# A transformer block on one core: order of the first work, and GpSimd in place of TensorE for the causal mask of the row maximum

### What does this kernel compute?

```
x = x + attention(layernorm(x))      # 16 heads of 8, rotary q and k, causal softmax
x = x + ffn(layernorm(x))            # r * (relu(k)^2 @ W_v.T), token shift
x = x + retention(layernorm(x))      # scores * 0.99^(i-j) for i >= j, no softmax
x = x + ffn(layernorm(x))
```

### What was edited?

It has these parts.

1. **Mask of the row maximum.** The mask matmuls of S0, S1 and S2 go, with `identb` and `future`. ACT copies both halves of `quad` to `sc` (`mcA*`, `mcB*`), POOL masks each half there with `affine_select` (`gmA*`, `gmB*`; 1024 elements for S0, 4 x 128 of the 1024 for S1 and S2), and DVE reduces both halves from `sc` (`mxA*`, `mxB*`). `quad` is free after ACT's second copy.
2. **E from masked k.** `Kp` and `Qblk` go. E uses `Kblk` and one plain copy `Qm` of the second transposition. E0 and E1 become eight matmuls of 256 columns in place of four of 512, E2 sixteen of 128 in place of eight of 256. `Kblk` now keeps the row of -1, so POOL clears the maximum's row in `rot` at the start of each `rotate`, and `turnQ` waits for that.
3. **First work.** `split_other_rows` moves from `apply_a(0)` to `rope_products(0)`; `mix_weights` to `apply_a(3)`, reading SBUF copies of the transposed weights that ACT makes in `norm_turn(1)`; `turn_weights` from `a_turn(0)` to `a_turn(1)`. The seven vectors are loaded by SP after x(7) and before `c_ret`. `VB` is cleared after `dev_a(3)`, not after `dev_a(0)`. DVE clears only the padding of `rot`. `f1_rk(0)`, not S0(0), waits for `mix_weights`. PE begins with 18 matmuls of 512 columns on ones, whose result is not used.
4. **New lists and banks.** `BANKS` and the order of all four engines' calls are replaced from end to end.

```diff
+WARM = 18
-        sc = sb("sc", [P, 2, 2 * 512])
+        sc = sb("sc", [P, 2, 2, 2 * 512])
@@ gpsimd
+            def clear_retention_values():
+                pool.memset(VB[:, :, :, :, :], 0.0).then_inc(cleared, 1)
@@ rotate
+                pool.memset(rot[:, i % 2, :, 0, :, HD], 0.0).then_inc(max_cleared, 1)
+            def hide_later_keys(i, k, half):
+                n = 3 * i + k
+                pool.wait_ge(scores_kept, 2 * n + half + 1)
+                scores = sc[:, n % 2, half, :].rearrange("p (h k) -> p h k", k=P if k == 0 else S)
+                diagonal = scores if k == 0 else scores[:, :, P:S]
+                pool.affine_select(out=diagonal, in_=diagonal, compare_op=ALU.is_ge, fill=-BIG, base=0,
+                                   pattern=[[0, 8 if k == 0 else 4], [-1, P]], channel_multiplier=1).then_inc(scores_masked, 1)
@@ scalar, keep_scores(i, k, half)
                 if n >= 2:
-                    act.wait_ge(scores_max, 2 * (n - 1))
-                act.activation(sc[:, n % 2, :], quad[:, 1024:2048], ACT.Copy).then_inc(scores_kept, 1)
+                    act.wait_ge(scores_max, 2 * (n - 2) + half + 1)
+                act.activation(sc[:, n % 2, half, :], quad[:, half * 1024:(half + 1) * 1024], ACT.Copy).then_inc(scores_kept, 1)
@@ vector
-            dve.memset(rot[:, :, :, :, :, :], 0.0).then_inc(rot_cleared, 1)
+            padding = rot[:, :, :, :, :, HD:PAD].rearrange("p m t w h c -> p (m t w h) c")
+            dve.memset(padding, 0.0).then_inc(rot_cleared, 1)
@@ row_max(i, k, half)
+                dve.wait_ge(scores_masked, 2 * n + half + 1)
+                src = sc[:, n % 2, half, :]
@@ tensor
-                        "S0": (scores_max, 6, 1), "S1": (scores_max, 6, 3), "S2": (scores_max, 6, 5),
+                        "S0": (scores_kept, 6, 2), "S1": (scores_kept, 6, 4), "S2": (scores_kept, 6, 6),
+            def warm_up():
+                pe.wait_ge(small_cleared, 4)
+                for n in range(WARM):
+                    pe.matmul(quad[:, 0:512], onesb[:, :], onesb[:, :].unsqueeze(1).to_broadcast([P, 4, P]), start=True, stop=True)
@@ S0
-                for g in range(NTILE):
-                    pe.matmul(quad[:, g * 512:(g + 1) * 512], identb, future, start=True, stop=False, skip_group_check=True)
@@ early_keys(i, s)
-                for g in range(NTILE):
-                    ins = pe.matmul(quad[:, g * 512:(g + 1) * 512].rearrange("p (n q) -> p n q", n=2), Kp[rows(g), i % 2, s, 0:P], Qblk[rows(g), i % 2, s, :, :],
-                                    start=True, stop=True, skip_group_check=True)
+                for n in range(2):
+                    for g in range(NTILE):
+                        ins = pe.matmul(quad[:, g * 512 + n * S:g * 512 + (n + 1) * S], Kblk[rows(g), i % 2, s, n, 0:P], Qm[rows(g), i % 2, s, :],
+                                        start=(n == 0), stop=True, skip_group_check=True)
@@ the lists of PE, before and after, their first calls
-            a_turn(0); a_qk(0); a_turn(1); a_v(0); a_qk(1); a_v(1); turnQ(0); turnK(0)
-            a_turn(2); turnQ(1); S0(0); turnK(1); a_turn(3); S1(0); a_qk(2); S2(0)
-            S0(1); turnQ2(0); a_v(2); S1(1); E0(0); a_turn(4); a_qk(3); E1(0)
+            a_turn(0); a_qk(0); a_v(0); a_turn(1); a_qk(1); a_v(1); turnQ(0); turnK(0)
+            S0(0); turnQ(1); a_turn(2); S1(0); turnK(1); S2(0); a_turn(3); S0(1)
+            a_qk(2); S1(1); turnQ2(0); a_v(2); S2(1); E0(0); turnQ(2); turnK(2)
@@ POOL's list, after, a stretch of images 2 to 5
+            gmB2(3); f1_sq(1); rm1(0); dev_a(7); dev_b(1); dev_f1(2); rotate(5); gmA0(4)
+            dev_f2(0); rm1(1); dev_b(2); gmA2(4); dev_r(1); gmB2(4); gmA0(5); f2_sq(0)
```

More of the change, by code:

```diff
@@ L252, in _ @@
                 load_x(i)
+            with nc.allow_non_contiguous_dma(reason="seven vectors onto partitions, once"):
+                for n, w in enumerate((f["mu_r"], f["mu_k"], b["bg"], b["gamma"], b["beta"], b["bq"], b["bk"])):
+                    sp.dma_start(vecs[:, n:n + 1], w.rearrange("(n o) -> n o", o=1)).then_inc(vecs_in, 16)
             sp.dma_start(cret[:, :], c["c_ret"]).then_inc(ret_in, 16)
@@ L375, in _ @@
                 act.dma_start(wf[:, n, :], w).then_inc(wf_in, 16)
-            def load_vectors():
-                with nc.allow_non_contiguous_dma(reason="seven vectors onto partitions, once"):
-                    for n, w in enumerate((f["mu_r"], f["mu_k"], b["bg"], b["gamma"], b["beta"], b["bq"], b["bk"])):
-                        act.dma_start(vecs[:, n:n + 1], w.rearrange("(n o) -> n o", o=1)).then_inc(vecs_in, 16)
             def norm_turn(i):
@@ L438, in q_block @@
                     act.wait_ge(st_full, 3 * (i - 1))
-                for n in range(2):
-                    ins = act.activation(Qblk[:, i % 2, :, n, :], psum("turnQ2", i)[:, :].rearrange("p (s q) -> p s q", s=2), ACT.Copy, scale=q_rows[:, n:n + 1])
-                ins.then_inc(Qblk_ready, 1)
+                act.activation(Qm[:, i % 2, :, :].rearrange("p s q -> p (s q)"), psum("turnQ2", i)[:, :], ACT.Copy).then_inc(Qm_ready, 1)
             def exponential(i, k):
@@ L850, in _ @@
[L850 to L852 removed]
+            stats_a(3); apply_a(3); mxA0(0); mxB0(0); stats_a(4); mxA1(0); mxB1(0); apply_a(4)
+            mxA2(0); mxB2(0); rope_products(2); mxA0(1); mxB0(1); mxA1(1); stats_a(5); mxB1(1)
@@ new lines, in _ @@
+            S0(0); turnQ(1); a_turn(2); S1(0); turnK(1); S2(0); a_turn(3); S0(1)
+            a_qk(2); S1(1); turnQ2(0); a_v(2); S2(1); E0(0); turnQ(2); turnK(2)
+            E1(0); a_turn(4); a_qk(3); E2(0); a_v(3); turnQ2(1); a_qk(4); S0(2)
+            turnQ(3); pv0(0); S1(2); pv1(0); pv2(0); S2(2); o_turn(0); turnK(3)
+            ctx_turn(0); E0(1); a_out(0); a_turn(5); E1(1); pv0(1); turnQ2(2); E2(1)
+            a_qk(5); pv1(1); E0(2); f1_turn(0); pv2(1); f1_rk(0); S0(3); o_turn(1)
+            f1_v(0); turnQ(4); ctx_turn(1); E1(2); a_out(1); pv0(2); E2(2); pv1(2)
@@ new lines, in _ @@
+            turnK(4); S1(3); a_v(4); b_turn(0); pv2(2); S2(3); o_turn(2); b_qk(0)
+            f1_turn(1); S0(4); ctx_turn(2); b_vg(0); turn_k(0); R0(0); f1_rk(1); turnQ2(3)
+            R1(0); b_kv(0); f1_v(1); a_out(2); E0(3); b_pv0(0); a_turn(6); E1(3)
+            b_pv1(0); b_turn(1); E2(3); b_qk(1); b_turn_o(0); turnK(5); S1(4); f1_turn(2)
+            b_vg(1); f1_rk(2); a_qk(6); turnQ(5); b_turn_n(0); R0(1); b_out(0); f1_v(2)
+            turn_k(1); a_v(5); b_kv(1); R1(1); pv0(3); pv1(3); b_pv0(1); pv2(3)
@@ new lines, in _ @@
+            S2(4); o_turn(3); f2_turn(0); b_turn(2); b_pv1(1); S0(5); b_turn_o(1); b_qk(2)
+            b_vg(2); f2_rk(0); R0(2); turn_k(2); a_turn(7); ctx_turn(3); f2_v(0); b_turn_n(1)
+            a_out(3); R1(2); a_qk(7); b_out(1); b_kv(2); S1(5); b_pv0(2); f1_turn(3)
+            b_pv1(2); turnQ2(4); f1_rk(3); f2_turn(1); S2(5); f2_rk(1); E0(4); f1_v(3)
+            turnQ(6); b_turn_o(2); E1(4); a_v(6); turnK(6); f2_v(1); E2(4); pv0(4)
+            pv1(4); b_turn(3); b_turn_n(2); S0(6); b_qk(3); pv2(4); S1(6); b_out(2)
```

389 lines of the change are left out of this document (187 added, 202 removed), and 12 rows, old and new, of the table BANKS.

### What does the profiler show before the change?

One profiled execution on the slowest core, in us unless ns is written; L12 is line 12 of the kernel. 1 busy time (PEld: TensorE's weight loads), 2 busy tenths in 40 slices (PEclk: granted clock), 3 DMA queues, 4 the chain that ended last, 5 costly groups with the idle time before them and its releaser, 6 DMA issues.

```text
span 312.7 us, 6687 instructions
## 1 busy us (share of the span) xinstructions
PE 254.2 (81%) x2547; PEld 166.3 (53%) x2547; DVE 200.9 (64%) x445; ACT 156.9 (50%) x235; POOL 112.4 (36%) x152
## 2 busy tenths in 40 slices
PE   0447678878999999998999889999898998688644
PEld 0235344435654666775666555865465766455523
DVE  7457864658098557988659757836736587656331
ACT  1016447749864784665544677556657442313210
POOL 7033004406550365035540162352245424430420
PEclk9999999999999999999999999999999999959977
DMA  5530000000000000000000000000000000000000
GB/s 169 143 118 1 2 0 0 3 0 3 2 0 2 2 1 2 2 0 20 0 2 20 0 2 2 13 6 19 0 4 2 0 2 0 19 2 19 0 19 17
DMA packets 7587, 4.83 MB, mean 15 GB/s; under 512 B 1522, under 2 KB 7300, under 8 KB 7556
## 3 DMA queue, kind: packets, MB, share of 16 engines
q1 hardware_dynamic: 5828, 4.08, 4.3%
q10 hardware_dynamic: 1728, 0.33, 0.5%
HBM read 3.36 MB, written 1.05 MB: 14 GB/s over the span
## 4 chain that ended last, share of the span: by engine, by line
PE 47%; issue 11%; ACT 9%; DVE 8%; POOL 5%; POOLq 0%; DVEq 0%; ACTq 0%
ACT P L448 5%; PE quad L1142 4%; PE quad L993 4%; PE quad L978 4%; PE small L1071 4%; PE small L1074 3%; PE small L1016 3%; PE small L1156 3%; DVE rot L663 3%; PE small L861 2%; DVE PR L789 2%; PE quad L1009 2%; PE quad L966 2%; PE small L1114 2%; PE quad L963 2%
## 5 line engine op out<-in xcount | busy, mean ns | idle before, releaser
L448 ACT ACTIVATE P<-quad 128x2048 f32<-128x2048 f32 x24 | 45.1, 1879 | 21.0 <-PE quad L993 14.3
L663 DVE TENSOR_REDUCE rot<-quad 128x4 f32<-128x1024 f32 (+1 forms) x24 | 29.3, 1221 | 19.6 <-PE quad L978 10.7
L333 POOL TENSOR_SCALAR_AFFINE_SELECT P<-P 128x1024 f32<-128x1024 f32 (+1 forms) x24 | 33.7, 1406 | 17.7 <-ACT P L448 17.7
L424 ACT ACTIVATE sc<-quad 128x1024 f32<-128x1024 f32 x24 | 24.6, 1023 | 26.0 <-PE quad L978 14.7
L663 DVE TENSOR_REDUCE rot<-sc 128x4 f32<-128x1024 f32 (+1 forms) x24 | 29.0, 1208 | 0.0
L340 POOL TENSOR_TENSOR f_ka<-f_kr 128x256 f32<-128x256 f32 x16 | 10.0, 630 | 35.9 <-ACT f_kr L483 35.9
L993 PE MATMUL quad<-Qblk,Kp 32*128 32x512 f32 x128 | 18.2, 637 | 5.0 <-DVE rot L663 2.5
L352 POOL TENSOR_SCALAR_AFFINE_SELECT PR<-PR 128x2048 f32<-128x2048 f32 x8 | 16.0, 2004 | 15.3 <-ACT PR L528 15.3
L789 DVE TENSOR_TENSOR PR<-quad,cret 128x2048 f32<-128x2048 f32 x8 | 18.3, 2288 | 4.3 <-PE quad L1142 4.3
L1142 PE MATMUL quad<-qH,qkS 32*128 32x512 f32 x128 | 18.2, 638 | 3.3 <-DVE PR L789 2.4
L286 POOL TENSOR_SCALAR norm_f_var<-norm_f_mv 128x2 f32<-128x2 f32 x16 | 3.6, 228 | 46.7 <-DVE norm_f_mv L576 46.7
(11 more groups left out here) (128 smaller groups left out, 555.5 us busy)
## 6 DMA issues: line engine op xcount, KB each, us to landing
x<-in_x SPq DMA_DIRECT2D x8, 128.0 KB, 3.0
out<-x SPq DMA_DIRECT2D x8, 128.0 KB, 1.8
cret<-in_c_ret SPq DMA_DIRECT2D x1, 896.0 KB, 6.4
rope<-in_c_rope SPq DMA_DIRECT2D x1, 512.0 KB, 3.6
first<-in_c_first SPq DMA_DIRECT2D x1, 66.0 KB, 2.9
wa<-in_a_Wq ACTq DMA_DIRECT2D x1, 64.0 KB, 2.7
wa<-in_a_Wk ACTq DMA_DIRECT2D x1, 64.0 KB, 3.1
PR<-in_f_W_r ACTq DMA_DIRECT2D x1, 64.0 KB, 2.4
```

What stands on the lines that cost most here:

```text
L333: pool.affine_select(out=weights, in_=weights, compare_op=ALU.is_ge, fill=0.0, base=0, pattern=[[0, 8 if k < 2 else 16], [1, P]], channel_ ...
L424: act.activation(sc[:, n % 2, :], quad[:, 1024:2048], ACT.Copy).then_inc(scores_kept, 1)
L448: act.activation(dst, quad[:, :], ACT.Exp, scale=SCALE).then_inc(exp_done, 1)
L663: dve.tensor_reduce(dst, src, AX_X, ALU.max).then_inc(scores_max, 1)
```

### How fast was the old version?

| | us |
|---|---|
| median of 3 runs | 315.44 (314.87 to 315.91) |
| the profiled execution, its own time | 314.42 |
| its span, first to last instruction | 312.7 |
| PE busy | 254.2 (81%), 2547 instructions |
| DVE busy | 200.9 (64%), 445 |
| ACT busy | 156.9 (50%), 235 |
| POOL busy | 112.4 (36%), 152 |
| chain that ended last: PE / issue / ACT / DVE / POOL | 47 / 11 / 9 / 8 / 5% |

### What was predicted before the run?

PE nearly bounds 88 to 240 us, the latency of quad's handover 28 to 88, small-step chains the end, and waits the start. -5.3 + 0.6 - 5.5 + 1.0 = -9.2 gives a 306.2 us median; range 298 to 317.

### Faster or slower?

Run time went down by 3.7%.

The changed kernel takes 303.56 us (302.17 to 307.9) against 315.15 us (312.57 to 315.91) for the kernel before, four executions each: a ratio of 0.9626 [0.9564, 0.9689], so 11.6 us faster. Timed again it took 303.39 against 312.5 us, 0.9712 [0.9655, 0.9768], 9.1 us.

The account below looks back on a forecast made before the run.

Parts of the forecast that it names:

- First work: Start of the kernel: S0(0) at 22.4 us in place of 27.68, -5.3 us; bounds -3.5 and -7.
- Latency stretch: 28 to 88 us: longer handover of quad by two copies against shorter fillings, +0.2 per image, three images, +0.6 us.
- Middle: 88 to 240 us: PE saves 11.1 less 2.0 for E2, 0.6 of it counts, -5.5 us; bounds -1 and -9.1.
- E2 with 32 loads: E2's doubled weight loads take 1.54 us, longer than a filling's 1.14: +0.4 us per image, five images, 2.0.
- Selects: New mask on POOL: 0.66 us per 512-element select, 4.9 us per image, 39 in all.
- port and queue, +1: DVE shut out by new GpSimd selects: 3.6 us more, a third on a path, +1 us; bounds 0 and +9.
- present loss of 7 us: DVE's estimated loss to the shared port in the kernel before, for 75 us of such POOL work.
- rival of GpSimd's queue: Each of eight images pays 2.0 us behind other work in POOL's queue, +16 us, 322.2; chance 0.13.
- Lists: Part 4, the new order of all engines' calls, costed at nothing: both are one order of the same steps.
- signs of error: S0(0) after 24.2 us; PE's middle share falling, idle ended by Qm; DVE's reductions waiting for POOL, delaying layernorms.
- Start only: Rival: PE's saving in the middle goes into waits, only the start gains, -3.7 us, 311.7; chance 0.22.
- port rival: Half of the 48 selects delay a path operation by 0.4 us, +9.6, gain gone, about 315.4; chance 0.08.

Follow-up runs that it names:

- e4: Changed kernel with a_v(0), a_v(1) and the split of the other rows moved behind S1(0) and apply_a(2); 301.12 us, ratio 0.9635.
- e1: Also e1_again: the changed kernel as it is, timed and profiled again for comparison; 303.39 us, ratio 0.9712 to the kernel before.
- e3: Changed kernel with twenty more matmuls on ones filling PE's wait between a_qk(0) and a_v(0); 301.22 us, ratio 0.9628.
- e7: Changed kernel without the 48 GpSimd selects, row maximum over all keys; 302.17 us, ratio 0.9665.
- e8: Kernel before with the mask matmuls left out and nothing in their place, row maximum over all keys; 307.42 us, ratio 0.979.
- e5: Changed kernel with the mask back on PE and the selects gone, two copies and new lists kept; 318.91 us, ratio 1.0189.
- e6: Changed kernel with each of the 48 GpSimd selects on the scores done twice; 319.2 us, ratio 1.021.
- e12: e11 without the 48 selects, row maximum over all keys; 295.83 us, ratio 0.9468.
- e10: Kernel before with part 3 (first work) and the mask matmuls left out, old lists, row maximum over all keys; 304.22 us, ratio 0.9719.
- e9: Kernel before with part 3 (first work) alone, a_v(0) ahead of a_turn(1), old lists otherwise, mask on PE; 310.3 us, ratio 0.9948.
- e11: e4 with mix_weights moved on to apply_a(4) and the clearing of VB to dev_a(5); 301.17 us, ratio 0.9627.
- e2: Changed kernel without the 18 warm-up matmuls on ones; 305.55 us, ratio 0.976.

### Why was the prediction right or wrong?

**The sum** held: 306.2 us forecast, 303.56 measured, well within the range; -9.2 us against -11.6 (and -9.1 when timed again). Its parts, in the two profiled executions; the last column counts the four moved steps (3.0 us) behind E2(7) in both:

| | predicted | measured | steps counted alike |
|---|---|---|---|
| until S0(0) | -5.3 | -2.7 | -2.7 |
| S0(0) to S0(2) | +0.6 | +2.8 | +2.8 |
| S0(2) to E2(7) | -4.5 (-5.5, port +1) | -2.5 | -5.5 |
| behind E2(7) | 0 | -7.9 | -4.9 |

At S0(2) the lists differ too, by three short steps each way, which shifts less than 1 us between the second row and the third. So the middle was right, the first two stretches came out 4.8 us worse than forecast, and the end, which was put at nothing, 4.9 us better. That these two cancel is luck.

**First work, -5.3: mis-sized.** The DVE part was right: `apply_a(0)` at 6.85 (predicted 6.9), `a_qk(0)` at the fast 1.03. Three terms fell short. The split, for whose end I took 14.1, ended at 15.0, with a subtraction of 1.64 us beside POOL's addition (0.69 for the same one later, in e4). `turnQ(0)` was put at 19.7 with the stretch "at the old, slow durations"; it stood at 21.62, because the split ended late and because `a_qk(1)` waited 1.03 us for ACT, where the copies of `wfT` had moved in. Behind it the eight transpositions took 1.92 us in place of 1.23. I had thought all of the old stretch slow; part of it was fast. (The bound of -3.5 was also wider than its terms: 15.3 for the split gives -4.1.) S0(0) at 24.94 went past the 24.2 that I named as a sign of error. The Trainium skill, "TensorE: Matmul & The Clock Gate", Part 1, "What's actually happening", says that an idle TensorE goes back to the half clock; e1 and e3 agree, 1.91 us for `a_qk(1)` behind an idle time of 5.24 and 1.02 behind one of 1.10.

**Latency stretch, +0.6.** The steady part was right: the period of `quad` is 3.28 us for 3.2, ended by ACT's copy, as predicted. What was missed is that the low clock reaches into it: 0.91 over 28 to 88 us, a 2.09 us filling S0(1) at 34.78, and 4.26 us to the next. In e3 the 3.1 us that were saved at S0(0) are 4.1 at S0(2), so 1.0 of the stretch's 2.8 is the clock. Without the selects (e7) it takes 32.0 us, for 33.2 in `e1_again` and 30.4 before: 1.1 us is theirs, where I had reckoned the port over the whole kernel. These two need not add up, and the rest is not told apart.

**Middle, -5.5, or -4.5 with the port: right, once the steps are counted alike.** "11.1 less 2.0, of which 0.6 count": for the mask alone 0.6 of 11.1 is 6.7, and e8 shows 6.5 here (181.1 to 174.6 between S0(2) and E2(7)). The handover that I put at nothing costs next to nothing: the new kernel without any mask (e7) takes 178.2 us there, 3.6 more than the old one without (e8), and 3.0 of these are the moved steps. The selects add 0.4 (178.6 in `e1_again`). What the prediction lacked is how the two halves of part 1 hang together. With the mask back on PE (e5) the stretch takes 189.2 us, 11.0 more than in e7, so there all of the mask's 11.1 us count. `quad` is in use all the time, and with two copies in series behind the scores everything that PE writes ahead of them is in series too: the mask costs 16.7 of its 17.8 us in the new kernel as a whole; in the old one, where the first reduction needed no copy, 6.6.

**E2 with 32 loads, +0.4 per image: wrong, no cost shows.** The 32 loads take 1.01 us, not 1.54, and lie beside matmuls of 1.17:

```profile
115.50 1.01 PEld L1037 LDWEIGHTS quad<-Qm,Kblk 32*128 32x128 f32 x32 [0.49 <-issue]
115.53 1.17 PE L1037 MATMUL quad<-Qm,Kblk 32*128 32x128 f32 x32 [0.28 <-ACT P L481]
```

**Selects, 0.66 us each and 39 in all; port and queue, +1.** The groups of the changed kernel (busy us and mean ns of one, then the idle time before):

```profile
L328 POOL TENSOR_SCALAR_AFFINE_SELECT sc<-sc 128x512 f32<-128x512 f32 x32 | 20.5, 645 | 14.4 <-ACT sc L450 14.4
...
L328 POOL TENSOR_SCALAR_AFFINE_SELECT sc<-sc 128x1024 f32<-128x1024 f32 x16 | 17.8, 1128 | 4.7 <-ACT sc L450 4.7
```

0.645 us and 38.3 in all. e7 gives 1.2 to 1.5 us for both costs together, near the +1; no row shows the present loss of 7 us from which that +1 was worked out. The rival of GpSimd's queue did not happen, but it was near: +15.8 is what e6 measured for double selects (that this is the rival's +16 is chance), and in e12 the single ones cost 5.3.

**Lists, 0: the largest error between the two traces.** "Both are one order of the same steps" said nothing about the end, which I had set aside as left alone "except for their order". Behind E2(7) that order carries -4.9 us. A part of it may be the execution shown: other executions of the kernel before had spans of 309.7 to 313.8 us with clocks of 0.991 to 0.955, so up to 3.0 us less than the 312.7 shown. And by the medians e10, with the old lists, a lighter start and no mask, is about as fast as the change.

**The signs of error.** Two of the three that I named came, though the number held. S0(0) was late. PE's share in the middle fell from 93 to 90%; but its idle time there was ended for the most part by ACT's exponentials and copies, none of it by `Qm`. And DVE's reductions did wait for POOL's selects, 9.0 us in five waits from 28 to 240 us, the longest 3.9; e7 shows that this cost little.

**Start only and port, rivals.** The first would have given 311.7 us with the mask's share lost in waits; e9 gives -2.3 for the start alone, and e8 and e5 show that the mask's share is not lost. The port rival is out by e7.

**Open.** New mask in the old lists wasn't tried, as GpSimd's order would have to be new anyway; so how much of e5's 1.9% loss is the second copy and how much the lists is not told apart. Nor is it known which move in the lists closes the gap behind E2(7), or how much of the 4.9 us another execution of the kernel before would show.

### What carries over to other kernels?

Where one tile is refilled without a pause, cost an operation by whether it stands in that tile's loop (write, drain, free), not by the engine's busy share: the same matmuls were worth 6.6 us in the old kernel and 16.7 behind two copies in series. Try the simplest parts alone: the lighter start and no mask in the old lists (e10) gave about as much as the whole change. When a timeline is cut at a mark, compare what each list has behind it, not the count of instructions: 532 and 530 were not the same work, and 3.0 of 7.9 us were steps that had moved across. Read the end of a kernel by itself, for PE's emptiest stretch and the granted clock right after it. Before work is moved to a half-idle engine, double it once: the first 38 us on GpSimd were nearly free, the next 37 cost 16.

### What was not expected of the hardware?

- Twenty matmuls on ones, 4.48 us of useless work in a wait, made the kernel 2.2 us faster (e3), through the clock behind it.
- A DVE `tensor_scalar` of 128x128 took 1.07 us at 24.26 in e4, beside POOL's selects, and 0.29 at 30.69 in e11; the layernorm pair at 22.71 in e11 took 2.19 us beside them, for 0.60 in the earlier trace rows. The reductions beside them stayed at 1.2 us. The Trainium skill, "SBUF — State Buffer", "Who interferes with whom", says that a reduction does not contend, and the mean of 1205 ns for 48 reductions agrees.
- The granted clock of the records can be wrong at the very start: without the warm-up (e2) it reads 1.00 from 20 to 28 us, as in the kernel before, while `a_qk(1)` took 1.91 us there in both, at 20.18 and at 21.73, the duration of the lower level.
